# The causal mask's products moved behind the score products in the first four attention tiles

## What was changed

In tiles 0 to 3 (`i < GT`) the two mask products are issued after the six score products rather than ahead of them, the first score product of each head opens the accumulation, the mask product closes it, and the mask products carry the increments of `s_sc`. Tiles 4 to 7 stay as they are.

```diff
                 banks = [score_banks(2 * m + h) for h in range(2)]
                 diag, c = i // GT, (i % GT) * P
-                for h in range(2):
-                    mm(ps[:, banks[h] + diag, c:c + P], ident_b[:, :], neg_a[:, :], start=True, stop=True, skip_group_check=True)
+                mask_last = i < GT
+                if not mask_last:
+                    for h in range(2):
+                        mm(ps[:, banks[h] + diag, c:c + P], ident_b[:, :], neg_a[:, :], start=True, stop=True,
+                           skip_group_check=True)
                 for part, (q, k) in enumerate(((q_hi, k_hi), (q_lo, k_hi), (q_hi, k_lo))):
                     for a in range(diag + 1):
                         w = min((i + 1) * P - a * 512, 512)
                         for h in range(2):
                             half = slice(h * DH, (h + 1) * DH)
                             last = mm(ps[:, banks[h] + a, 0:w], q[half, pair, :], k[half, pair, a * 512:a * 512 + w],
-                                      start=(part == 0 and a < diag), stop=(part == 2), skip_group_check=True)
-                            if part == 2 and a == diag:
+                                      start=(part == 0 and (a < diag or mask_last)), stop=(part == 2 and not mask_last),
+                                      skip_group_check=True)
+                            if part == 2 and a == diag and not mask_last:
                                 last.then_inc(s_sc, 1)
+                if mask_last:
+                    for h in range(2):
+                        mm(ps[:, banks[h], c:c + P], ident_b[:, :], neg_a[:, :], start=False, stop=True,
+                           skip_group_check=True).then_inc(s_sc, 1)
```

## What the kernel has to compute

```python
scores = jnp.einsum('bqgnh,bknh->bnqk', gq, k) / jnp.sqrt(jnp.float32(d_head))   # d_head = 64
causal = jnp.triu(jnp.ones((s, s), dtype=bool), k=1)
scores = jnp.where(causal, IGNORE, scores)
pattern = jax.nn.softmax(scores, axis=-1)
z = jnp.einsum('bknh,bnqk->bqnh', v, pattern)
attn_out = jnp.einsum('bqnh,nhd->bqd', z, W_O)
```

## The kernel as it stood

| what | before |
|---|---|
| median of three runs (us) | 545.56 |
| lowest, highest (us) | 543.79, 545.84 |
| the profiled execution's own time (us) | 544.66 |
| its span in the trace (us) | 542.8 |
| TensorE matmul busy, share of span | 93% |
| TensorE share of the chain that ended last | 83% |
| mask products' first start, tile 4's first mask product (us from start) | 192.18, 239.47 |

### One profiled run, no edit

One profiled execution on the slowest core, in us unless ns is written; L12 is line 12 of the kernel. 1 busy time (PEld: TensorE's weight loads), 2 busy tenths in 40 slices (PEclk: granted clock), 3 DMA queues, 4 the chain that ended last, 5 costly groups with the idle time before them and its releaser, 6 DMA issues.

```text
span 542.8 us, 10008 instructions
## 1 busy us (share of the span) xinstructions
PE 507.2 (93%) x3307; PEld 417.1 (77%) x3308; DVE 350.3 (65%) x859; ACT 277.8 (51%) x520; POOL 182.8 (34%) x235
## 2 busy tenths in 40 slices
PE   8989989989989998989999999748999999999994
PEld 5648968978968866767778888637888888888883
DVE  5976879448447346656767676716677777777760
ACT  2594544235123356655657554306666667766651
POOL 3028549973022033332332110300333333333332
PEclk9999999999999999999999999869999999999998
DMA  8999020000010079000000006950222122222211
GB/s 324 402 339 317 3 79 0 1 1 0 2 40 0 1 277 381 32 31 21 11 32 21 12 21 221 361 146 21 41 40 30 30 37 39 39 39 39 29 18 22
DMA packets 25813, 47.47 MB, mean 87 GB/s; under 512 B 2224, under 2 KB 21168, under 8 KB 25392
## 3 DMA queue, kind: packets, MB, share of 16 engines
q1 hardware_dynamic: 21408, 41.76, 22.0%
q0 software_dynamic: 4080, 5.15, 6.4%
q10 hardware_dynamic: 288, 0.08, 0.1%
HBM read 32.01 MB, written 14.98 MB: 87 GB/s over the span
## 4 chain that ended last, share of the span: by engine, by line
PE 83%; ACT 5%; DVE 5%; DMA 3%; issue 2%; POOL 1%; POOLq 0%; SPq 0%; ACTq 0%; DVEq 0%
PE ps L1824 16%; PE ps L1844 11%; PE ps L1606 8%; PE ps L1711 6%; PE ps L1696 6%; PE ps L1726 6%; PE ps L1669 4%; PE ps L1635 4%; PE ps L1747 3%; PE ps L1832 3%; PE ps L1501 3%; PE ps L1673 2%; PE ps L1690 1%; PE ps L1588 1%; DMA work<-expert_in 1%
## 5 line engine op out<-in xcount | busy, mean ns | idle before, releaser
L1824 PE MATMUL ps<-split,xsT 128*128 128x512 f32 (+1 forms) x414 | 95.6, 385 | 1.0 <-DVE split L1405 1.0
L1824 PEld LDWEIGHTS ps<-split,xsT 128*128 128x128 f32 x414 | 76.4, 192 | 13.5 <-issue 1.2
L1405 DVE TENSOR_TENSOR split<-early,split 128x1408 fp32r<-128x1408 f32 x46 | 72.7, 1622 | 6.2 <-ACT split L869 5.8
L625 POOL TENSOR_TENSOR rstd<-mhalf 128x1 f32<-128x1 f32 x23 | 21.7, 943 | 129.7 <-ACT work L865 129.7
L1844 PE MATMUL ps<-mid,work 128*128 x276 | 63.4, 379 | 0.8 <-ACT work L858 0.8
L869 ACT CAST split<-early 128x1408 fp32r x46 | 62.6, 1365 | 0.8 <-issue 0.8
L1247 DVE TENSOR_REDUCE nmax<-ps 128x1 f32<-128x128 f32 (+7 forms) x64 | 45.5, 752 | 21.2 <-PE ps L1696 20.9
L1844 PEld LDWEIGHTS ps<-mid,work 128*128 128x128 f32 x276 | 52.0, 190 | 7.0 <-issue 1.0
L1387 DVE TENSOR_TENSOR work<-work,ps 128x704 f32<-128x704 f32 x23 | 20.4, 888 | 44.9 <-PE ps L1824 44.9
L854 ACT ACTIVATE work<-ps 128x704 f32<-128x704 f32 x22 | 16.8, 762 | 48.4 <-PE ps L1824 48.4
L626 POOL DMA_INDIRECT out<-work,slot_i x23 | 35.8, 1557 | 4.1 <-issue 1.7
(11 more groups left out here) (255 smaller groups left out, 1128.7 us busy)
## 6 DMA issues: line engine op xcount, KB each, us to landing
early<-m_w SPq DMA_DIRECT2D x16, 704.0 KB, 8.7
expert_in<-pad SPq DMA_DIRECT2D x8, 1040.0 KB, 12.2
mid<-m_w SPq DMA_DIRECT2D x8, 640.0 KB, 9.4
work<-expert_in SPq DMA_DIRECT2D x23, 130.0 KB, 2.9
early<-factors SPq DMA_DIRECT2D x1, 2048.0 KB, 11.6
early<-wq SPq DMA_DIRECT2D x1, 2048.0 KB, 15.8
mid<-f_w SPq DMA_DIRECT2D x1, 2048.0 KB, 20.5
rows<-x_in SPq DMA_DIRECT2D x4, 256.0 KB, 3.7
```

The costliest lines, as they stand in the source:

```text
L1405: V.tensor_tensor(lo, expert_w(e, w), hi.bitcast(F32), ALU.subtract).then_inc(s_wlo[w], 1)
L1824: last = mm(up_flat[:, c0:c1], xsT[px][b][:, k, :], split_w[pw][:, k, c0:c1], start=(k == 0 and px == pw), stop=(k == KD - 1 and px == 1))
```

## A guess before measuring

TensorE was taken to bound the first four attention tiles. Of at most 16 x 0.09 = 1.4 us gained, most should return, leaving 0.4: 545.56 less 0.4 gives 545.2 us, range 543.4 to 546.8 us.

## Timing with the edit

About level: a run takes 0.4% less time than it did.

The kernel with the mask's products behind the scores takes 541.66 us (median of 22 runs, 539.44 to 543.94) against 543.58 us before (median of 22 runs, 540.57 to 545.99). The ratio is 0.996, with a 95% interval of 0.9943 to 0.9977: 0.4% faster, and clear of the scatter.

The account below looks back on a forecast made before the run.

Parts of the forecast that it names:

- TensorE bounds these tiles: First four attention tiles: TensorE busy 9.18, 9.18 and 10.00 us of three 10 us stretches, VectorE and ScalarE below 7.6 us.
- the row maxima and exponentials would not matter: Behind the scores, tiles 0 to 3: they should move by no more than about 0.1 us, taken up by their slack.
- the balance: Tiles 0 to 3: 0.09 us a step could be gained, at most 1.4 us; most should return, 0.4 us kept.
- those two places: Next transposes' load behind short mask products, first query load behind value products or the wait: most of 1.4 us returns.
- The feared loss: Each step's first query load fully exposed behind the wait, mask pair keeping 0.22 us: 2.9 us more, giving 548.5 us.
- The base: Whole kernel before the change: 545.56 us, from which 0.4 us was taken; the spread of three earlier runs entered the range.
- "Within 0.5%": Whole kernel: time changes by no more than 0.5% either way, chance 0.84; faster or slower by more, 0.08 each.

## Review

### Why the prediction was wrong

The main cause of the 0.4% is one change of TensorE's array shape less in most steps of the first four tiles. In rows by columns, the value products use the array as 128\*64, mask products and transposes as 128\*128, and scores as 64\*128. With the mask in front a step went 128\*64, 128\*128, 64\*128, 128\*128; with the mask behind, it goes 128\*64, 64\*128, 128\*128, and the next work has the mask's shape. This holds for 11 of 16 steps and, over all 16, leaves 11 changes fewer. The work behind is 0.10 to 0.15 us shorter in 15 of the steps, the mask pair about 0.1 us longer in 4, and the four tiles took 45.76 instead of 47.29 us, a saving of 1.53 us. The runs put the whole kernel at 0.996 of before, by the interval 0.9943 to 0.9977, or 1.3 to 3.1 us of 543.58; the 1.53 us of one pair of traces lie inside it. "Mode switching requires drain" is how the Trainium skill says it (TensorEngine Tiling (Array Packing), Tiling Modes, Key Properties); the traces agree, with the weight loads standing still for 0.07 to 0.37 us at nearly all such places within the four tiles before and after, and for at most 0.05 us where the shape stays and no semaphore is waited for. The places that show only 0.02 us stand behind products of eight columns.

- That TensorE bounds these tiles held: with the mask moved, TensorE's steps became shorter, and the four tiles with them.
- That the row maxima and exponentials would not matter also held. With the mask in its old place ahead of the scores, but each mask product only in the 64 rows of its head (which leaves out half of the mask), the kernel took 541.9 us, ratio 0.9963: the same kind of saving from TensorE's products alone.
- The step that failed is the balance: a gain of at most 0.09 us a step, because short mask products ahead of the scores leave part of the first query load uncovered, of which "most of it should return at those two places" (the load behind the mask pair, and the first query load behind the value products or the wait), so 0.4 us net. The cause was wrong, not only the size. The gain did not come at the query load: the scores cost 0.89 us behind the value products as against 0.90 us behind the mask. Its 0.09 us is also what the mask pair's 0.22 and 0.13 us in two steps before differ by; the scores behind them cost 0.90 us in both, and the 0.13 us stand behind other full-row products, so this was a sign of the shape. And nothing returned at the two places: the next transposes became shorter (0.37 to 0.23 us for a pair), not longer. What came back, about 0.1 us in each of four steps, came from a third place, where the mask pair had followed other full-row products. The net was 1.53 us, not 0.4.
- The feared loss, a first query load exposed in each step and 2.9 us more, did not come: value products and scores differ in shape, as value products and mask did, so the load there was held back in both orders.
- The base was off as well. The forecast took 545.56 us, the median of three runs; over 22 runs the same kernel has 543.58. So of the 3.5 us between 545.2 and 541.66, about 2.0 are the base, and the rest is the mis-sized gain. The range, 543.4 to 546.8, had been drawn about that base: its lower end is the lowest of the three runs, 543.79, less 0.4, where 22 runs went down to 540.57. It missed the time. "Within 0.5%" was the likeliest outcome and came true, but for another reason than the one given.

That it is the shape was shown from three sides. With the mask ahead but in the shape of the scores the four tiles took 45.12 us; about 0.06 us a step of that is the shorter mask pair, and the scores behind it took 0.75 instead of 0.90 us. With the full-row mask in the midst of the scores, mostly two changes a step more than behind them, they took 50.36 us and the kernel 546.25 us (ratio 1.0042). In both of these kernels the signal that the scores are complete hangs on the last score products, as before the change, so its place is not what saves or costs. And in tiles 4 to 7, half-row masks ahead took 99.15 us and full-row masks behind 100.14 us, against 101.88 us.

How the 0.10 to 0.15 us of one change divide into emptying the array and an uncovered load was not measured apart. The traces point to the load. The price goes with its length: 0.10 us where the load behind the change takes 98 ns (the products that keep TensorE busy, the mask pair), 0.14 to 0.15 us where it takes 140 to 190 ns. It does not go with the pause ahead of the load: behind score products of 128 columns the loads pause for 0.07 us, behind those of 512 columns for 0.36 us, and the scores cost 0.72 us behind eight-column logits, with a pause of 0.02 us, and 0.73 us behind value products, with 0.17 us. Nor is the difference between the 1.53 us of the stretch and the 2.2 us that the ratio gives resolved: the interval is wider than that.

### What to carry to other kernels

When TensorE bounds a stage, write down the array shape of each product in its order and count the places where it changes; group products of one shape, and put an odd one beside a neighbour that shares its shape. In the loads' rows such a place mostly shows as idle time in front of the first load of the new shape, but the length of that pause is not its price. Do not count the places where the engine waits for a semaphore anyway, and take the base of a forecast no finer than the scatter of the few runs that it rests on.

### What the runs showed of the hardware

- A change of shape is worth 0.10 to 0.15 us to the product behind it; 11 fewer over 16 steps saved 1.53 us, 0.14 us for each, and 30 more, with the mask in the midst of the scores, cost 4.60 us, 0.15 us for each.
- The pause of the loads at a change lasted longer behind wider score products, 0.07 us behind 128 columns and 0.36 us behind 512, while the price stayed at 0.10 to 0.15 us.
- A change of type alone held no load back: bf16 mask products in 64 rows were followed by fp32r score loads 0.01 us later, where the full-row ones were followed after 0.22 us.
- Where TensorE waited for the exponentials ahead of the scores, the first load stood idle for 0.25 us with and without a change of shape, in the step of tile 4 that was read; over tiles 4 to 7 these waits average 0.23 and 0.22 us.
- TensorE's granted clock between 30 and 50 us differed between traces of the same code (0.91 or 1.00), and the projections ended anywhere from 190.72 to 194.81 us; so a difference of 1.5 us is read in a stretch, not in one span.
